# New order of a transformer kernel's opening, weight quantisation spread over more steps, inverse roots on GpSimd, and filler products on TensorE

### What is the reference?

```python
def _layernorm(x, axis=-1, eps=1e-05):
    m = jnp.mean(x, axis=axis, keepdims=True)
    v = jnp.var(x, axis=axis, keepdims=True)
    return (x - m) / jnp.sqrt(v + eps)
...
q_in = x @ Wq + _lora(x, q_down, q_up, q_alpha)
k_in = org_ctx @ Wk + _lora(org_ctx, k_down, k_up, k_alpha)
v_in = org_ctx @ Wv + _lora(org_ctx, v_down, v_up, v_alpha)
out = _attention(q_in, k_in, v_in) + _attention(q_in, ipa_ctx @ Wk_ipa, ipa_ctx @ Wv_ipa)
return out @ Wo + bo + _lora(out, o_down, o_up, o_alpha)
...
logits = jnp.einsum('bhtd,bhpd->bhtp', Q, K) / math.sqrt(dq) + bias + extra   # second block
...
def block_quant(v, m_bits, bk):                                                # third block
    amax = jnp.max(jnp.abs(vb), axis=-1, keepdims=True)
    e = jnp.floor(jnp.log2(jnp.maximum(amax, tiny)))
    scale = jnp.exp2(e - m_bits)
    q = jnp.round(vb / scale) * scale
```

### What was edited?

The low-rank factors of k are loaded first of all, and alpha before the identity. The first products and copies stand in another order: keys of steps 0 to 2 and values 0 to 3 are made before the first step, and the products of the q factors come after the first keys. `bit_root` is gone; GpSimd computes the inverse root with one `pow` (`inverse_root`), and VectorE waits for it. The eight passes of VectorE over the feed-forward weights (four maxima, four sums), before in steps 5 to 8, now stand in steps 4 to 11, and the second `finish_weights` goes from step 10 to step 11 of GpSimd. In `keep_busy` TensorE multiplies a tile of ones by a tile of zeros into a bank that is not in use: 12 + 12 times in the opening, 13, 4 and 3 times in the last block.

```diff
+            load_lora("k")
             sp.dma_start(X[:], d["x"].rearrange("(t p) d -> p t d", p=P)).then_inc(S["ld_x"], 16)
+            sp.dma_start(alpha[:], d["alpha"].partition_broadcast(P)).then_inc(S["ld_alpha"], 16)
             sp.dma_start(ident[:], d["ident"]).then_inc(S["ld_x"], 16)
-            load_lora("k")
-            sp.dma_start(alpha[:], d["alpha"].partition_broadcast(P)).then_inc(S["ld_alpha"], 16)
             load_lora("v")
...
+            def inverse_root(n):
+
+                part = slice(0, TILES) if n == 0 else slice((n - 1) % TILES, (n - 1) % TILES + 1)
+                pool.wait_ge(S["ln_var"], n + 1)
+                if n == 0:
+                    pool.wait_ge(S["minus_half_ready"], 1)
+                pool.tensor_tensor(rstd[:, part], var[:, part], minus_half[:, part], ALU.pow).then_inc(S["rstd_ready"], 1)
...
             split_ctx(0)
+            inverse_root(0)
             query_zeros(1)
...
-                if i == 10:
+                if i == 11:
+                    inverse_root(1)
                     finish_weights(1)
...
             causal(0)
+            inverse_root(2)
             causal(1)
+            inverse_root(3)
+            inverse_root(4)
             c_hidden_rounded(0)
...  ScalarE
             first_loads()
-            xnT_copy()
             weight_high("k", 0, wk_hi, a_wk, "wk_hi_ready")
             key_copy(0)
+            xnT_copy()
             weight_high("v", 0, wv_hi, a_wv, "wv_hi_ready")
             key_copy(1)
+            value_copy(0)
+            key_copy(2)
+            value_copy(1)
             query_copy(0)
-            value_copy(0)
+            value_copy(2)
             image_copy(0)
-            value_copy(1)
+            value_copy(3)
             image_keys_copy(0)
-            value_copy(2)
+            exps(0)
             weight_high("v", 1, wv_hi, a_wv, "wv_hi_ready")
-            exps(0)
-            value_copy(3)
             weight_high("k", 1, wk_hi, a_wk, "wk_hi_ready")
...  VectorE
             def b_input(t):
...
-                bit_root(slice(t, t + 1))
+                dve.wait_ge(S["rstd_ready"], 2 + t)
...
             def c_input(t):
...
-                bit_root(slice(t, t + 1))
+                dve.wait_ge(S["rstd_ready"], 4 + t)
...
+            ctx_high(0)
             first_norm()
             scale_alpha()
-            ctx_high(0)
             merge("k", 0)
             merge("k", 1)
             keys_low(0)
+            first_normalise()
             merge("v", 0)
             merge("v", 1)
+            key_low(0)
             values_low()
-            key_low(0)
+            key_low(1)
             merge("q", 0)
             merge("q", 1)
-            key_low(1)
+            key_low(2)
             query_low(0)
...
                 if i == 5:
-                    weight_maxima(0, 0)
+                    weight_maxima(0, 1)
                 if i == 6:
                     weight_units(0)
                     weight_sums(0, 0)
                 if i == 7:
-                    hidden_bias()
+                    weight_sums(0, 1)
+                if i == 8:
                     weight_maxima(1, 0)
-                if i == 8:
-                    add_bias("a", 1)
+                if i == 9:
+                    weight_maxima(1, 1)
                     weight_units(1)
-                    weight_sums(1, 0)
+                if i == 11:
+                    weight_sums(1, 1)
...
                 if i == 5:
-                    weight_maxima(0, 1)
+                    add_bias("a", 1)
                 if i == 6:
-                    weight_sums(0, 1)
                     query_low(2)
-                if i == 7:
-                    weight_maxima(1, 1)
                 if i == 8:
-                    weight_sums(1, 1)
+                    hidden_bias()
+                if i == 9:
+                    weight_sums(1, 0)
...
                 if i == 4:
+                    add_bias("a", 0)
                     merge("o", 2)
                     merge("o", 3)
+                    weight_maxima(0, 0)
...  TensorE
+            def keep_busy(count, spare):
+
+                for _ in range(count):
+                    pe.matmul(spare[:], ones[:], fcrow[:, 0:512], start=True, stop=True)
...
+            pe.wait_ge(S["ones_c"], 1)
+            pe.wait_ge(S["fcrow_zero"], 1)
+            keep_busy(12, turn[1])
             lora_product("k", 0)
             lora_product("k", 1)
-            first_transposes()
             lora_product("v", 0)
             lora_product("v", 1)
+            keep_busy(12, turn[1])
+            keys(0)
+            first_transposes()
+            keys(1)
             lora_product("q", 0)
             lora_product("q", 1)
-            keys(0)
             values(0)
-            keys(1)
+            keys(2)
+            values(1)
             queries(0)
-            values(1)
+            values(2)
             image_products(0)
-            values(2)
+            values(3)
             image_keys(0)
+            scores(0)
             lora_product("v", 2)
             lora_product("v", 3)
-            values(3)
-            scores(0)
...
             c_hidden(0)
+            keep_busy(13, bank[4])
             c_transpose_input(1)
             c_hidden(1)
             c_transpose_hidden(0, 0)
+            keep_busy(4, bank[4])
             c_transpose_hidden(0, 1)
             c_output(0, 0)
             c_output(0, 1)
+            keep_busy(3, bank[2])
             c_transpose_hidden(1, 0)
```

More of the change, by code:

```diff
@@ L64 @@
 TINY = 2.0 ** -126
-RSQRT_GUESS = 0x5F1FFFF9
-RSQRT_SLOPE, RSQRT_TOP = 0.703952253, 2.38924456
 MERGES = [("k", 0), ("k", 1), ("v", 0), ("v", 1), ("q", 0), ("q", 1), ("v", 2), ("v", 3), ("k", 2), ("k", 3),
@@ L107, in build @@
         rstd = sb("rstd", [P, TILES])
-        newton = sb("newton", [P, TILES])
-        newton2 = sb("newton2", [P, TILES])
+        minus_half = sb("minus_half", [P, TILES])
         bias_o = sb("bias_o", [P, D])
@@ L210, in build @@
             ipa_full ipa_done vipa_in0 vipa_in1
-            ln_stats ln_aggr ln_var ln_step xn_ready xnT_full xnT_done
+            minus_half_ready ln_stats ln_aggr ln_var rstd_ready xn_ready xnT_full xnT_done
             ctx_hi_ready ctx_lo_ready ctx_split k_full k_hi_ready k_done v_full v_done q_full q_hi_ready q_done kipa_hi_ready kipa_done
@@ L431, in c_hidden_rounded @@
                 take_rounding_off(pool, 0, h)
+            def inverse_root(n):
[4 more added lines that the diff above has]
+                pool.tensor_tensor(rstd[:, part], var[:, part], minus_half[:, part], ALU.pow).then_inc(S["rstd_ready"], 1)
             fill = pool.to_reg(NEG)
+            pool.memset(ones[:], 1.0).then_inc(S["ones_c"], 1)
             pool.memset(fcrow[:], 0.0).then_inc(S["fcrow_zero"], 1)
+            pool.memset(minus_half[:], -0.5).then_inc(S["minus_half_ready"], 1)
             query_zeros(0)
-            pool.memset(ones[:], 1.0).then_inc(S["ones_c"], 1)
             split_ctx(0)
+            inverse_root(0)
             query_zeros(1)
@@ L588, in _ @@
             first_loads()
-            xnT_copy()
             weight_high("k", 0, wk_hi, a_wk, "wk_hi_ready")
             key_copy(0)
+            xnT_copy()
             weight_high("v", 0, wv_hi, a_wv, "wv_hi_ready")
             key_copy(1)
+            value_copy(0)
+            key_copy(2)
+            value_copy(1)
             query_copy(0)
-            value_copy(0)
+            value_copy(2)
             image_copy(0)
-            value_copy(1)
+            value_copy(3)
             image_keys_copy(0)
-            value_copy(2)
+            exps(0)
             weight_high("v", 1, wv_hi, a_wv, "wv_hi_ready")
-            exps(0)
-            value_copy(3)
             weight_high("k", 1, wk_hi, a_wk, "wk_hi_ready")
             for i in range(STEPS):
-                if i + 2 < STEPS:
+                if i and i + 2 < STEPS:
                     key_copy(i + 2)
@@ L667, in _ @@
         def _(dve):
[L668 to L674, removed]
             def variances(tiles, first):
@@ L679, in variances @@
                     dve.wait_ge(S["ln_stats"], first + n + 1)
-                    then("ln_aggr", dve.bn_aggr(mv[:, t, :], stats[:, t, :]))
+                    dve.bn_aggr(mv[:, t, :], stats[:, t, :]).then_inc(S["ln_aggr"], 1)
                 part = slice(tiles[0], tiles[-1] + 1)
[L682 to L707, removed]
+                dve.wait_ge(S["ln_aggr"], first + len(tiles))
+                dve.tensor_scalar(var[:, part], mv[:, part, 1], EPS, None, ALU.add).then_inc(S["ln_var"], 1)
             def normalise(dst, t):
@@ L722, in first_norm, with first_normalise @@
                 variances(range(TILES), 0)
-                bit_root(slice(0, TILES))
+            def first_normalise():
+                dve.wait_ge(S["rstd_ready"], 1)
                 for t in range(TILES):
@@ L1028, in _ @@
                     head_outputs(i - 1)
-                if i + 2 < STEPS:
```

(3 more changed lines are left out.)

### Where does the old version spend its time?

One profiled execution on the slowest core, in us unless ns is written; L12 is line 12 of the kernel. 1 busy time (PEld: TensorE's weight loads), 2 busy tenths in 40 slices (PEclk: granted clock), 3 DMA queues, 4 the chain that ended last, 5 costly groups with the idle time before them and its releaser, 6 DMA issues.

```text
span 202.9 us, 3422 instructions; the slowest of 8 cores (198.4 to 202.9 us)
## 1 busy us (share of the span) xinstructions
PE 168.5 (83%) x1239; PEld 124.5 (61%) x1240; DVE 131.9 (65%) x372; ACT 81.3 (40%) x193; POOL 35.8 (18%) x59
## 2 busy tenths in 40 slices
PE   0079596787999999959899999999989999983764
PEld 0033383246767777846688888888758996661232
DVE  0485512057496577999998858573537958668991
ACT  2011313254555632743554677162223442625321
POOL 6031000342052000062080042000040040000210
PEclk9999997896999999996999999999999999999555
DMA  5998999401920003950000002402402500000001
GB/s 121 224 261 210 314 228 234 148 2 20 317 84 3 3 0 110 363 206 1 5 3 0 3 2 68 146 0 104 95 13 102 108 4 2 0 3 0 0 0 52
DMA packets 14550, 18.05 MB, mean 89 GB/s; under 512 B 5531, under 2 KB 9891, under 8 KB 14534
## 3 DMA queue, kind: packets, MB, share of 16 engines
q1 hardware_dynamic: 13990, 16.78, 28.2%
q10 hardware_dynamic: 544, 1.05, 2.5%
HBM read 16.45 MB, written 1.32 MB: 88 GB/s over the span
## 4 chain that ended last, share of the span: by engine, by line
PE 63%; DVE 20%; DMA 5%; ACT 4%; issue 4%; SPq 2%; DVEq 0%
PE bank L1172 9%; PE bank L1156 8%; PE bank L1226 7%; DMA factors_q<-in_lora_q 5%; PE bank L1187 4%; PE bank L1219 4%; PE bank L1299 4%; PE bank L1313 4%; PE bank L1324 3%; PE bank L1140 3%; PE bank L1201 2%; DVE w_raw L849 2%; DVE w_amax L837 2%; PE bank L1114 2%; PE bank L1097 2%
## 5 line engine op out<-in xcount | busy, mean ns | idle before, releaser
L487 ACT ACTIVATE kT_hi<-bank 128x504 fp32r<-128x504 f32 x16 | 9.5, 592 | 38.7 <-PE bank L1156 38.6
L1187 PE MATMUL bank<-kT_hi,qbd_hi 128*128 128x256 f32 x32 | 10.5, 329 | 5.2 <-DVE kT_lo L762 3.3
L515 ACT ACTIVATE pr<-bank,negmax 128x252 f32<-128x252 f32 x32 | 14.6, 464 | 0.0
L795 DVE TENSOR_SCALAR pr<-pr,rinv 128x252 f32<-128x252 f32 x32 | 14.2, 486 | 0.6
L762 DVE TENSOR_TENSOR kT_lo<-bank,kT_hi 128x504 fp32r<-128x504 f32 x16 | 10.8, 675 | 5.0 <-ACT kT_hi L487 4.9
L1172 PE MATMUL bank<-wv_hi,ctx_hi 128*128 128x512 f32 x16 | 8.7, 544 | 6.0 <-ACT v L494 3.4
L1219 PEld LDWEIGHTS bank<-pT,v 128*64 128x64 f32 x256 | 9.1, 142 | 6.3 <-issue 5.4
L1097 PE MATMUL bank<-factors_k 32*128 32x512 f32 x8 | 3.2, 888 | 11.2 <-DMA factors_k<-in_lora_k 11.2
L416 POOL TENSOR_TENSOR w_q<-w_raw,w_unit 128x2048 bf16<-128x2048 f32 x2 | 7.3, 3648 | 24.4 <-DVE w_raw L849 24.4
L1219 PE MATMUL bank<-pT,v 128*64 128x64 f32 x256 | 11.4, 234 | 0.1
L424 POOL TENSOR_SCALAR_AFFINE_SELECT ex<-ex 64x1024 f32<-64x1024 f32 x4 | 4.6, 1142 | 37.8 <-DMA ex<-z_scratch 37.6
(11 more groups left out here) (168 smaller groups left out, 436.6 us busy)
## 6 DMA issues: line engine op xcount, KB each, us to landing
w_ipa<-in_W_ipa SPq DMA_DIRECT2D x4, 384.0 KB, 16.1
a_wv<-in_Wv SPq DMA_DIRECT2D x2, 512.0 KB, 13.0
a_wq<-in_Wq SPq DMA_DIRECT2D x2, 512.0 KB, 15.1
a_wo<-in_Wo SPq DMA_DIRECT2D x1, 1024.0 KB, 17.8
w_raw<-in_w_fc SPq DMA_DIRECT2D x1, 1024.0 KB, 6.6
w_raw<-in_w_proj SPq DMA_DIRECT2D x1, 1024.0 KB, 8.7
b_wq<-in_b_Wq SPq DMA_DIRECT2D x1, 1024.0 KB, 7.2
b_wk<-in_b_Wk SPq DMA_DIRECT2D x1, 1024.0 KB, 9.2
```

Source lines behind the costliest of these rows:

```text
L515: m = act.activation(pr[q][:, b, 0:ORG], s_view[q][:, b, 0:ORG], ACT.Exp, bias=negmax[q][:, 0, b:b + 1], accum_out=sums[q][:, 0, b:b + 1])
L795: dve.tensor_scalar(pr[q][:, b, 0:ORG], pr[q][:, b, 0:ORG], rinv[q][:, 0, b:b + 1], None, ALU.mult)
L1187: m = pe.matmul(s_view[i % 2][:, b, :], q[n % 2][:, p].rearrange("p b h n -> p b (h n)")[:, b, :], key[i % RING][:, b, :], start=(k == 0), ...
```

### What were the times without the change?

| | |
|---|---|
| measured, median of 3 | 204.79 us |
| the profiled execution's own time | 204.4 us |
| its span, slowest core (all: 198.4 to 202.9) | 202.9 us |
| PE busy (TensorE matmul) | 168.5 us, 83% |
| DVE busy (VectorE) | 131.9 us, 65% |
| ACT busy (ScalarE) | 81.3 us, 40% |
| POOL busy (GpSimd) | 35.8 us, 18% |

### What was predicted before the run?

The prediction saw most to gain in the opening's chain of loads, merges and copies, with TensorE at half speed, and VectorE pacing steps 4 to 9. Sum: 204.8 - 9 + 1 - 1.3 - 1.2 = 194.3 us, range 189 to 199.

### What happened to the run time?

Run time went up by 4.3%.

The changed kernel took 213.0 us (median of four runs, 211.26 to 226.64), the kernel before 204.3 us (median of four, 202.56 to 204.8); the ratio is 1.043, with a 95% interval of 1.030 to 1.055. The forecast was 194.3 us. In some runs the cores of one die show a lower clock and the time is longer, and such runs (here the one of 226.64 us) are left out of all ratios and of the 212.65 us that the experiments are compared with. The ratios of the experiments are to runs of the kernel before from the same session (203.7 and 204.0 us). The profiled execution took 211.26 us, with a span of 209.7 us on its slowest core (206.6 to 209.7), against 202.9 us before (198.4 to 202.9).

The account below looks back on a forecast made before the run.

Parts of the forecast that it names:

- 1 us given back in the middle: Middle steps: about 2.5 us gained by spreading VectorE's passes, against a new wait of about 3.5 us in step 11.
- Opening: Up to and around the first scores: faster clock, q factors off the path and fewer bank waits save 9 us (5 to 13).
- six groups of five products: Opening, 18 to 43 us: two key and four value groups would save up to 0.97 us each at full clock.
- Spreading the weight passes: Middle, where VectorE sets the pace in steps 4 to 9: spreading its passes gives about 2.5 us.
- A new wait in step 11: Last sum, GpSimd's 3.65 us subtraction and TensorE's transposes of its result share step 11: a wait of about 3.5 us.
- The root on GpSimd: End: one power on GpSimd with a round trip takes 0.5 to 1 us, saving about 1.3 us.
- The filler at the end: Last eight products at full clock, about 0.95 instead of 1.89 us; with the transposes before them 1.2 us saved.
- The way to a slower result: Half-clock filler delays first keys 3 us, clock stays low, step 11 wait reaches 5 us: about 207 us; slower given 0.02.

### Why was the prediction wrong?

It said 194.3 us: 9 us off the opening, 1 us given back in the middle (2.5 gained, 3.5 lost) and 2.5 us off the end (1.3 by the root on GpSimd, 1.2 by the filler products). Measured were 213.0 us against 204.3 us.

**The main cause, whose size it missed in one place and which it missed altogether in two: GpSimd's instructions run in order, and after the change small results that others need stand there behind large operations whose inputs are late.** In step 12 and in block two the change put them there. In the opening GpSimd's order stayed, and the input of the large operation moved behind the first scores. Three reorderings undo just that: the root goes ahead of the masking, the last weight sum and its subtraction go two steps and one step earlier, and the products of the second half of v go back ahead of the first scores, with the copy of its high part ahead of the first exponentials. With all three the kernel took 196.05 us, 4.0% less than before the change and 16.9 us less than with it. Each alone brought the ratio to before from 1.043 to between 1.018 and 1.023. The Trainium skill, "Trainium Architecture — The Big Picture", section "Inside one NeuronCore", says that each engine has its own instruction stream and that they meet only through semaphores; the trace agrees, with 0.2 us copies on GpSimd that start at 118.11 us, right behind a 3.64 us operation from 114.52 us that they have no data in common with.

- **Opening, 9 us expected.** The direction up to the first scores held: they came 7.9 us earlier on the slowest cores (43.01 to 35.15 us), 6.4 us in the median of the eight. Its sum counted six groups of five products as running at half clock before the change, but the last two, at 39.16 and 41.79 us, took 1.38 and 1.39 us and had little to give. The step that failed was to stop at the first scores. The low-rank products of the second half of v had moved from before the first scores to behind them. The high part of v then waited for them and for the first exponentials, GpSimd's low part started at 41.65 us, and the key columns of the second scores stood behind it. TensorE waited 7.30 us. Of the 7.9 us only 1.4 were left at the second scores on the slowest core, and nothing in the median (44.7 us before, 44.8 after). With these products and the copy put back ahead, the second scores came at 38.57 us instead of 45.31 and the kernel took 209.64 us, at a ratio of 1.022.
- **Spreading the weight passes, 2.5 us expected.** Between the second scores and those of step 11 the slowest core gained 2.8 us, but the median of the eight only 1.2 (0.7 to 3.0). No run changes these passes alone, and that the slowest core's figure met the forecast was in part luck.
- **A new wait in step 11, 3.5 us expected.** A wait was right, its place and size were not. TensorE stood not at the transposes of the weights but already at the scores of step 12, which need GpSimd's key columns, and so could not do the keys in the meantime: 5.88 us. After that the scores took 1.62 us and the keys 2.13 us, which took 0.71 and 1.16 us a step later, and the 16 transposes 1.73 us instead of 0.91 before the change: the granted clock was 0.50 from 118 to 124 us. The stretch from the scores of step 11 to the residual of the second tile cost 8.6 us (6.1 + 2.4, rounded apart), 8.0 in the median. With the sum two steps and the subtraction one step earlier the kernel took 207.25 us.
- **The root on GpSimd, 1.3 us off the end expected.** At the end it was right: 0.66 us of waiting instead of a 2.0 us chain on VectorE, and 1.4 us less from the last residual to the normalisation. But the same power in the second tile of block two stood behind a masking that waits for a transfer. VectorE waited 6.48 us, until 156.57 us, TensorE 3.05 us of it, and the stretch cost 4.8 us (3.2 in the median of the cores, 1.3 to 4.8). The prediction priced the round trip and never asked what stands ahead of the root in GpSimd's queue. With the root ahead of the masking the kernel took 208.47 us.
- **The filler at the end, 1.2 us expected.** From the last residual to the last output it was 14.8 instead of 17.2 us, 2.4 us less for the root and the clock together; 2.5 were expected. Without any filler it was 15.7 us, so the filler gave 0.9 of it. The last eight products alone gave 0.68 us, not 0.95.
- **The way to a slower result.** The prediction named filler at half clock that holds the first keys back by 3 us, a clock that stays low, and a wait of 5 us in step 11. The last came to 5.88 us. The second dozen did hold the first keys back: their data were ready at 15.80 us and they started at 18.59. But without any filler the kernel took 217.1 to 220.3 us, more than with it. The filler was a gain, and the 2% chance of slower left out the queue that decided it.

The clock made the waits dearer: the 5.88 us in step 12 cost 8.0 us in the median. The Trainium skill, "TensorE: Matmul & The Clock Gate", section "Wait — 56ns, not 53.3ns?", gives 426.7 ns from start to start of 512-column products at 1.2 GHz and 215.7 ns at 2.4 GHz. The trace agrees with the first, 0.43 us after that wait (120.10 to 120.52 us); at full clock it shows 0.23 to 0.24 us, a little more than the page.

What stays open: why the granted clock falls on some cores and not on others, which moves the metric, as it takes the slowest core (see the 0.81 of full clock below). The filler of the opening and that of the end were only left out together.

### What carries over to other kernels?

When work is moved to an engine with slack, or a producer is moved later, list for each instruction of that engine's queue what now stands ahead of it and when that will have its inputs; the price of the operation (0.54 us here) says nothing of the 6.5 us behind a masking. A gain read at one milestone is kept only if the next one moves too (here 6.4 us at the first scores and nothing at the second), so follow every small input of the next stage back through its queue. An "issue" wait before a product with a semaphore on a small operation is best looked up in a timeline of all engines. Read the milestones of a kernel on all cores: where they differ, the slowest one alone can mislead.

### What did the runs show of the hardware that was not expected?

- VectorE's two subtractions for the low part of k took 3.02 us in all while GpSimd's subtraction ran from 41.65 to 43.99 us, and 1.29 us before the change, when the two didn't overlap. GpSimd's took its usual 2.34 us. The Trainium skill, "SBUF — State Buffer", section "SBUF: two separate sides", describes a port pair that VectorE and GpSimd lock for a whole instruction; the trace agrees, as the first of the two ran from 42.13 us until after GpSimd's end and the second, from 44.47 us, took 0.68 us.
- A power on GpSimd for 128 x 1 values takes 0.54 us, and 0.70 us for 128 x 2 in the opening; VectorE can go on 0.04 us later.
- Filler of 44 products that nobody reads was worth about 5 us (212.65 against 217.3 us), although its second dozen ended 2.8 us after the data for the first keys had come.
- Within one execution of a kernel that was the same on all cores, spans went from 196.5 to 209.0 us. Two cores of one die were granted 0.81 of full clock from 165 to 185 us, the six others 1.00.
- The first keys of the changed kernel started between 14.15 and 19.18 us on the eight cores of one execution, so a single core's start of the opening is known to a few us only.
